# Scatters of 128 rows instead of 125 to the expert lists, and null rows stored in 16 pieces during the aggregation

### What is the reference?

```python
# x (3125, 256), src/dst (53125,)
xn = layernorm(x)
x = x + gnn(xn, src, dst, w, W1, W2, W3) + mix(xn[None], Wq, Wkv, Wproj, bproj)[0]
# gnn: agg = segment_sum(xn[dst], src); relu MLP 256->64->32->256 of agg + w*xn; + xn
tokens = layernorm(x)
probs = softmax(tokens @ router_w.T)          # 8 experts
rw, re = top_k(probs, 2); rw = rw / rw.sum(-1)
out = tokens
for e in range(8):
    y = gelu(tokens @ w1[e] + b1[e]) @ w2[e] + b2[e]
    out = out + combine[:, e:e+1] * y         # combine holds rw at re, else 0
x = x + out
```

### Which lines change?

The row buffer and the slot buffer get 128 partitions. The three added partitions of the rows are filled once from the input, and their slots hold a number beyond the lists, so that the bound of the scatter drops them. The 128 null rows in front of the sixteen lists, which two DMAs stored early, are now stored by sixteen DMAs, one after each of the transposes 2 to 17. The null rows behind the lists are stored as before. Other lines only follow the new shape of the buffers.

```diff
-        rows = sb("rows", [TP, NT, ROW])
-        xb = rows[:, :, 0:D]
+        rows = sb("rows", [P, NT, ROW])
+        xb = rows[0:TP, :, 0:D]
...
-        slot_i = sb("slot_i", [TP, NT, 2], I32)
+        slot_i = sb("slot_i", [P, NT, 2], I32)
...
+            sp.dma_start(rows[TP:P, :, 0:D], a["x"][0:(P - TP) * NT].rearrange("(p t) d -> p t d", p=P - TP)
+                         ).then_inc(rows_filled, 16)
...
-                lists = xs[r2 * RR:r2 * RR + NX * CAP, :].rearrange("(e n) d -> n e d", e=NX)
-                sp.dma_start(lists[0:P], null[:].rearrange("p (a d) -> p a d", a=1).to_broadcast([P, NX, ROW])
-                             ).then_inc(nulls_stored, 16)
...
                 if t == 0:
                     store_z(G - 1)
+                if 2 <= t < 2 + 2 * NX:
+                    r2, e = divmod(t - 2, NX)
+                    at = r2 * RR + e * CAP
+                    sp.dma_start(xs[at:at + P, :], null[:]).then_inc(nulls_stored, 16)
...
-            sp.wait_ge(nulls_stored, 64)
+            sp.wait_ge(nulls_stored, (2 + 2 * NX) * 16)
...
+            nc.gpsimd.memset(slot_i[:], 4 * RR).then_inc(slots_set, 1)
...
+            pool.wait_ge(rows_filled, 16)
+
             def send(t, r2):
                 nc.gpsimd.indirect_dma_start(xs, bass.IndirectOffsetOnAxis(slot_i[:, t, r2:r2 + 1], 0),
-                                             rows[:, t, :], None).then_inc(sent[r2], 16)
+                                             rows[:, t, :], None, bounds_check=2 * RR - 1, oob_is_err=False
+                                             ).then_inc(sent[r2], 16)
...
+            dve.wait_ge(slots_set, 1)
             add_graph(0)
```

More of the change, by code:

```diff
@@ L297, in build @@
             "xt_ready", "xT_done", "w_copied", "hid_ready", "gelu_done", "y_ready", "ys_done"))
+        slots_set, rows_filled = sem("slots_set"), sem("rows_filled")
         passed, restored, below_done = sem("passed"), sem("restored"), sem("below_done")
@@ L456, in set_tables @@
                 pool.wait_ge(rows_set, 4)
-                nc.gpsimd.tensor_copy(rows[:, :, D], token_of[:]).then_inc(rows_set, 1)
+                nc.gpsimd.tensor_copy(rows[0:TP, :, D], token_of[:]).then_inc(rows_set, 1)
             def keep(t):
@@ L999, in scale @@
                 tiles = slice(g * J, (g + 1) * J)
-                nc.vector.tensor_scalar(rows[:, tiles, D + 3], std2[:, g % 2, :], 1.0, None, ALU.add)
-                nc.vector.tensor_copy(rows[:, tiles, D + 4], mv2[:, g % 2, :, 0])
+                nc.vector.tensor_scalar(rows[0:TP, tiles, D + 3], std2[:, g % 2, :], 1.0, None, ALU.add)
+                nc.vector.tensor_copy(rows[0:TP, tiles, D + 4], mv2[:, g % 2, :, 0])
                 chain(nc.vector.reciprocal(rstd2[:, g % 2, :], std2[:, g % 2, :]))
@@ L1028, in weigh @@
                 chain(nc.vector.tensor_scalar(exs[:], ex[:], 1.0, None, ALU.add))
-                chain(nc.vector.reciprocal(rows[:, tiles, D + 1], exs[:]))
-                chain(nc.vector.tensor_tensor(rows[:, tiles, D + 2], rows[:, tiles, D + 1], ex[:], ALU.mult))
+                chain(nc.vector.reciprocal(rows[0:TP, tiles, D + 1], exs[:]))
+                chain(nc.vector.tensor_tensor(rows[0:TP, tiles, D + 2], rows[0:TP, tiles, D + 1], ex[:], ALU.mult))
                 dve.wait_ge(pos_ready, g + 1)
@@ L1037, in weigh @@
                 chain(nc.vector.tensor_reduce(slot_f[:], place[:].rearrange("p j (r x) -> p j r x", r=2), AX_X, ALU.add))
-                nc.vector.tensor_copy(slot_i[:, tiles, :], slot_f[:]).then_inc(slot_done, 1)
+                nc.vector.tensor_copy(slot_i[0:TP, tiles, :], slot_f[:]).then_inc(slot_done, 1)
                 if g + 1 < G:
```

### What does the profiler show before the change?

How to read it: one execution, slowest core, us unless ns; L and a number is a source line. 1 busy time by engine, 2 the same in 40 slices (tenths; PEclk the granted TensorE clock), 3 DMA queues, 4 the chain that set the end, 5 groups by cost and what they waited for, 6 DMA issues and landing times. The chain is left out here.

```text
span 506.8 us, 10230 instructions
## 1 busy us (share of the span) xinstructions
PE 452.9 (89%) x3373; PEld 340.8 (67%) x3373; DVE 326.4 (64%) x880; ACT 271.1 (53%) x620; POOL 230.8 (46%) x259
## 2 busy tenths in 40 slices
PE   2999899997899999999998989964499999999994
PEld 1788678774566666556664556651399999999993
DVE  3586355885577777767771368857078888766662
ACT  1775435447677777667773365740244444444441
POOL 5034647345311111111111004788777775687775
PEclk9999979999999999999999898965799999999998
DMA  8807901385667685556767001333555554367763
GB/s 217 176 4 183 233 5 26 106 253 126 141 131 131 131 131 131 131 130 131 131 131 131 3 1 33 85 85 83 142 146 152 151 149 127 77 111 119 116 111 35
DMA packets 122227, 58.73 MB, mean 116 GB/s; under 512 B 95574, under 2 KB 119362, under 8 KB 122175
## 3 DMA queue, kind: packets, MB, share of 16 engines
q1 hardware_dynamic: 107614, 42.82, 37.9%
q0 software_dynamic: 13744, 14.39, 13.7%
q10 hardware_dynamic: 816, 0.85, 0.7%
HBM read 19.14 MB, written 20.34 MB: 78 GB/s over the span
## 5 line engine op out<-in xcount | busy, mean ns | idle before, releaser
L622 ACT CAST region_a<-bank 128x500 bf16<-128x500 f32 (+1 forms) x175 | 111.5, 667 | 47.6 <-PE bank L1233 40.3
L538 POOL DMA_INDIRECT xs<-rows,slot_i x50 | 61.0, 1220 | 53.2 <-issue 47.5
L1244 PE MATMUL bank<-region_a,region_z 125*64 125x500 bf16 (+1 forms) x525 | 71.5, 369 | 4.4 <-DMA region_a<-region_a 4.4
L1233 PEld LDWEIGHTS bank<-region_a 128*128 128x128 bf16 x625 | 40.6, 101 | 45.2 <-issue 32.2
L1441 PE MATMUL bank<-region_a,region_c 128*128 128x128 f32 x512 | 69.6, 279 | 0.0
L512 POOL COPY wide<-den 125x256 f32<-125x256 f32 x25 | 11.4, 456 | 126.1 <-DVE den L920 126.1
L1233 PE MATMUL bank<-region_a 128*128 128x125 bf16 x625 | 64.8, 220 | 3.9 <-ACT region_a L622 2.6
L1452 PE MATMUL bank<-region_c,region_a 128*128 128x256 f32 x256 | 65.7, 379 | 0.0
L1441 PEld LDWEIGHTS bank<-region_a,region_c 128*128 128x128 f32 x512 | 63.6, 195 | 0.3
L691 ACT ACTIVATE region_a<-bank,region_c 128x128 f32<-128x128 f32 x128 | 40.2, 366 | 34.5 <-PE bank L1441 34.5
L556 POOL DMA_INDIRECT out<-region_a x32 | 51.7, 1614 | 15.4 <-issue 13.3
(11 more groups left out here) (219 smaller groups left out, 774.7 us busy)
## 6 DMA issues: line engine op xcount, KB each, us to landing
region_a<-xs SPq DMA_DIRECT2D x64, 130.5 KB, 2.5
region_w<-in_w SPq DMA_DIRECT2D x4, 1024.0 KB, 9.6
rows<-in_x SPq DMA_DIRECT2D x5, 560.0 KB
xs<-null SPq DMA_DIRECT2D x2, 1044.0 KB, 14.7
xs<-null SPq DMA_DIRECT2D x2, 913.5 KB, 11.2
ztab<-region_z SPq DMA_DIRECT2D x5, 234.4 KB
out<-region_a POOLq DMA_INDIRECT x64, 3.2
xs<-rows,slot_i POOLq DMA_INDIRECT x50, 3.9
```

The lines of the kernel that those rows point to most:

```text
L538: nc.gpsimd.indirect_dma_start(xs, bass.IndirectOffsetOnAxis(slot_i[:, t, r2:r2 + 1], 0), rows[:, t, :], None).then_inc(sent[r2], 16)
L622: nc.scalar.copy(to, chunk_ps[n % 2][:, 0:w * TP].rearrange("p (c t u) -> p c t u", c=w, t=NT)).then_inc(adj_done, 1)
L1233: last = nc.tensor.matmul(chunk_ps[n % 2][:, (c - lo) * TP:(c - lo + 1) * TP], loh[:, t % 2, c, :], koh[:, t % 2, c, 0:TP], start=True, st ...
L1244: last = nc.tensor.matmul(block_out(b), zparts[:, t, part, :], adjT[0:TP, t % 2, lo:hi, 0:TP], start=False, stop=False, skip_group_check=True)
```

### How fast was the old version?

| | us |
|---|---|
| median of 3 runs | 508.23 (507.04 to 508.70) |
| the profiled execution | 508.8, its span 506.8 |
| PE busy | 452.9 (89%) |
| DVE busy | 326.4 (64%) |
| ACT busy | 271.1 (53%) |
| POOL busy | 230.8 (46%) |
| scatters to the lists, L538, x50 | 61.0 |
| scatters to the output, L553, x32 / adding, L556, x32 | 32.8 / 51.7 |

### Faster or slower?

The edit saved 1.3% of the run time.

Ten runs of each kernel on the same chips: 501.64 us median (498.43 to 503.31) after, 508.27 us (506.23 to 510.51) before; the ratio is 0.9867 with a 95% interval of [0.9843, 0.9891]. The profiled execution of the changed kernel took 503.5 us, its span 501.6 us.

The account below looks back on a forecast made before the run. The prediction took GpSimd's scatter chain to bound the stretch up to the first chunk load, and TensorE the expert loop from there. Sum: 508.2 - 4.5 - 1.0 + 0.5, about 502.5 us, range 499 to 506.5.

Parts of the forecast that it names:

- Shorter scatters: Routing on GpSimd: 128-row scatters save 17 x 0.19 = 3.2 us, the last may land 1 us earlier; together about 4.5 us.
- From there the loop moves up as a whole.: Expert loop from its first chunk load: bound by TensorE, it moves up as a whole; up to 6.52 us can be taken.
- The early stage: Before the aggregation: moving two 1 MB null-row stores out relieves the DMA queues; 1 us gained, up to 2.5 possible.
- The sixteen small stores of null rows between the transposes: Aggregation: the stores enter the queue of the transposes and should fit between two; 0.5 us charged in all.
- The fear: Aggregation: each store delays the transpose behind it by 1.25 us, sixteen times 20 us, about 523 us; slower: 0.08.

### Why was the prediction right in its sum, and where it missed?

The time was forecast at 502.5 us and came out at 501.64. Not all of the steps held. Two errors, a gain put at 1 us that measured 3.3 and a loss of 3.2 us at the end that was not foreseen, offset each other, so that the sum is this close is in part luck.

- **Shorter scatters.** The forecast was that a scatter to the lists drops from 1.19 us to the 1.00 us of a 128-row one, that only those after the last wait for slots (at 329.38 us) count, that this saves 17 x 0.19 = 3.2 us, and that the last lands 1 us earlier, about 4.5 us in all. (Between the two starts that the forecast used lie 16 scatters and not 17, which is 3.0 us.) Measured: 1.19 to 0.97 us per scatter, 3.9 us from there to the start of the last first-choice scatter (24.74 to 20.85 us), 1.0 us at the landing. The whole stretch from first scatter to first chunk load fell from 49.0 to 43.8 us. The step held, with 5.2 us for 4.5. A bound on the 125-row scatters alone left them at 1.19 us, and 128 rows with none dropped (the three added ones written to spare rows) took 0.97 us, so it is the number of rows and not the bound or the dropping; 126 rows already took 0.99 us. How the engines were used shows in the DMA shares (tenths, 40 slices of 0.2 us, 320 to 328 us), with 125 rows and with 128:

```profile
DMA  3333100045232315241422272242324432322053
```

```profile
DMA  1000194000089000000000000003930000980000
```

  With 125 rows the transfers trickle, mostly at 0.1 to 0.5 of the 16 DMA engines; with 128 they are bursts that reach 0.8 and 0.9. The packets of a scatter divide its rows into 5 equal shares with 125 rows, 14 with 126 and 16 with 128, and the time to landing is 3.9, 3.0 and 2.7 us. The Trainium skill, DMA: Bandwidth & Descriptors, section Why a DMA increments its semaphore by 16 and not by 1, has the rule: a transfer runs on the largest number of engines up to 16 that divides the outermost size of both its sides, here the row count. The traced packets agree with it in these three counts. Why GpSimd itself is busy 1.19 us with five shares and 0.97 us with sixteen is not shown; a 125-row scatter has 66 more packets of 16 bytes than a 128-row one.

- **"From there the loop moves up as a whole."** This is the step that failed: the prediction let the whole rest of the kernel follow the first chunk load. That load came 10.3 us earlier in the profile and the last transposing matmul of the expert loop 8.7 us, but the end only 5.2 us. The drain with which GpSimd ends the kernel took 9.27 us instead of 6.09. In the profiles of all eight kernels it is 6.08 to 6.09 us with 125-row scatters, 8.32 us with 126 and 9.26 to 9.27 us with 128, dropped rows or not, and the stretch from the last transposing matmul to the end is 12.5, 14.9 and 16.0 to 16.1 us. The loop itself shows no such pattern: from the first load to that matmul pass 134.7 to 136.7 us in the eight. The drain outlasts the last landing by 5.8 us instead of 2.2, so it sets the end. The prediction took the end of the kernel for fixed.

- **The early stage was mis-sized.** One us was set on taking the two 1 MB stores of null rows out, up to 2.5 as possible. With that part alone the kernel took 502.44 us against 505.74, ratio 0.9936 [0.9909, 0.9963], so 3.3 us, with 1.9 to 4.6 by the interval; the first transpose of the aggregation came 4.2 to 6.4 us earlier (at 113.6 us, against 117.8 to 120.0 in the four profiles with those stores early). Row gathers that landed in 9.5 us land in 5.0 us. VectorE's wait of 4.24 us for them goes, with it TensorE's idle 3.09 us, and then the clock, which had been granted at 0.50 from 65 to 70 us after that idle time, stays at 1.00: 31 matmuls in those 5 us instead of 17. The other three kernels with those stores early had TensorE busy for only 1.5 to 2.7 us of the 5 us up to 65 us, and then a clock of 0.66, 0.71 and 0.82 from 65 to 70 us; in all four without them TensorE was busy throughout and the clock was 1.00. The prediction priced a part of the wait and left out the clock that fell behind it.

- **The sixteen small stores of null rows between the transposes** were charged 0.5 us. With them alone moved, first to last transpose took 153.0 us, as against 152.4 to 153.7 in the four profiles without them: nothing to be seen. The fear was that each would make TensorE wait 1.25 us for the transpose behind it, as after the one store of a table there. It was unfounded, though not for lack of nearness: in the changed kernel the next transpose is issued 1.5 to 3.1 us behind a store of null rows, and 1.6 us behind the table store in the kernel before. Yet in the stretch of these stores TensorE waits for a transpose twice, by 0.5 and 0.7 us, in the profiles with the sixteen stores and in those without them. The wait behind the table store (1.25 to 1.87 us) comes in the four profiles in which the clock was 1.00 from 113 to 125 us and not in the other four, though all eight have that store, so it does not hang on the store alone. The changed kernel's own profile shows 155.6 us from first to last transpose, but with the clock at 0.50 from 113 to 125 us, before the first of the sixteen stores. With the three added rows written to spare rows instead of dropped, and the same sixteen stores, the clock was 1.00 there and the stretch 152.7 us. So the stores do not cause the difference; with one profile of each kernel, what lowered the clock there stays open. The windows, 113 to 125 us, of the changed kernel and of the one with nothing dropped:

```profile
113.00:125.00 12.00, 9.93 (x57) 5.57 (x57) 8.27 (x7) 6.63 (x12) 6.42 (x4) 0.50 0.74 154
```

```profile
113.00:125.00 12.00, 9.65 (x92) 6.08 (x92) 9.10 (x10) 9.24 (x16) 6.54 (x5) 1.00 0.88 172
```

**The main cause of the outcome** is that the two 1 MB stores of null rows leave the stage in which they slowed the row gathers: 3.3 us of the 6.6, shown by that part alone (502.44 against 505.74 us). The scatters of 128 rows shorten the routing by 5.2 us in the profile, of which the longer drain takes back 3.2.

**What stays open.** With the 128-row scatters alone the median was 504.70 against 505.74 us, and the interval of the ratio, 0.9964 to 1.0023, reaches from 1.8 us faster to 1.2 us slower; 5.2 less 3.2 is 2.0. Yet the whole change (0.9867) gained more than the null rows alone (0.9936), by some 3.5 us, and the intervals do not meet. The two ratios come from separate sets of runs, though, in which the kernel before itself took 508.27 and 505.74 us, and in a third set (506.79 us before) the changed kernel with nothing dropped has 0.9899 with an interval [0.987, 0.9929] that meets both. So the scatters' share lies somewhere between nothing and 3.5 us. What the drain does in its extra time was not found: it grows with the shares into which a scatter is divided (5, 14, 16), while the packets of GpSimd's queue fall (13744, 10544, 9744).

### What carries over to other kernels?

Count the rows of a scatter from GpSimd by what they divide into: a tile of 125 rows paid 0.2 us more per scatter on GpSimd and 0.9 to 1.2 us more to landing than one of 126 or 128 rows, and padding rows may be dropped by a bound or sent to spare rows, as either cost the same here. Whether it pays has to be measured: alone it brought this kernel nothing clear of noise. Keep bulk stores that nobody waits for away from the moments at which small gathers lie on the path, and put them where the DMA engines have gaps; price such a wait with what the clock of TensorE does after it. And when a chain moves up, look at what ends the kernel: a time saved on GpSimd's transfers can come back in its last instruction.

### What did the runs show of the hardware that was not expected?

- GpSimd's closing drain depends on the transfers that it issued: 6.09 us with fifty scatters of 125 rows, 8.32 us with 126, 9.27 us with 128, and it sets the end of the kernel.
- The packets of a scatter of 125, 126 and 128 rows divide the rows into 5, 14 and 16 equal shares, and the scatter lands in 3.9, 3.0 and 2.7 us.
- Plain stores of 2.1 MB more ahead of five small gathers hardly changed the gathers' landing (9.5 to 10.1 us median), although 4.0 MB of such stores instead of 1.9 MB had doubled it from 5.0 us: the gathers do not wait for all bytes stored ahead of them.
- A bound with three dropped rows per scatter costs nothing on GpSimd: 0.972 us with it against 0.973 us with all 128 rows written.
